# Two graph layers on one core: the second normalisation by scale and shift, and the end of the last batch rearranged

**Profiler page.** How to read it: one execution, slowest core, us unless ns; L and a number is a source line. 1 busy time by engine, 2 the same in 40 slices (tenths; PEclk the granted TensorE clock), 3 DMA queues, 4 the chain that set the end, 5 groups by cost and what they waited for, 6 DMA issues and landing times.

```text
span 316.1 us, 7991 instructions
## 1 busy us (share of the span) xinstructions
PE 306.3 (97%) x2532; PEld 304.4 (96%) x2532; DVE 239.3 (76%) x807; ACT 194.7 (62%) x420; POOL 241.4 (76%) x224
## 2 busy tenths in 40 slices
PE   7999999999999999999999999999999999999991
PEld 7899899999999999999999999999999999999991
DVE  2974888777779777778877777977777897777893
ACT  4465666676667566656666665756766666666550
POOL 2515677878988788897888888788789778888767
PEclk9999999999999999999999999999999999999997
DMA  6500102220122211011121012212101111200013
GB/s 201 170 13 0 36 3 66 68 67 33 37 68 68 68 66 43 24 66 66 66 66 66 34 33 66 66 66 66 44 36 53 66 66 66 66 33 2 33 36 133
DMA packets 10640, 18.43 MB, mean 58 GB/s; under 512 B 1152, under 2 KB 2304, under 8 KB 10624
## 3 DMA queue, kind: packets, MB, share of 16 engines
q1 hardware_dynamic: 10336, 17.96, 17.1%
q10 hardware_dynamic: 288, 0.26, 0.3%
HBM read 9.83 MB, written 8.39 MB: 58 GB/s over the span
## 4 chain that ended last, share of the span: by engine, by line
PE 77%; POOL 10%; issue 6%; DVE 3%; ACT 2%; POOLq 1%; ACTq 0%
POOL x L909 4%; PE ps_h L244 4%; PE ps_h L240 4%; PE ps_h L236 4%; PE ps_x1T L266 4%; PE ps_y L236 4%; PE ps_o L240 4%; PE ps_v L244 4%; PE ps_v L236 4%; PE ps_g L240 4%; PE ps_g L236 4%; PE ps_y L240 4%; PE ps_o L244 4%; PE ps_o L236 4%; PE ps_v L240 4%
## 5 line engine op out<-in xcount | busy, mean ns | idle before, releaser
L909 POOL TENSOR_SCALAR x<-r,mv,rstd 128x256 f32<-128x256 f32 x62 | 75.8, 1233 | 0.0
L892 POOL TENSOR_TENSOR x_l<-x_in,x_h 128x512 fp32r<-128x512 f32 x30 | 39.0, 1301 | 34.9 <-ACT x_h L470 31.8
L701 DVE CUSTOM_DVE_ANT_0 ssq_diag<-ps_ssq,ident 128x128 f32<-128x128 f32 x60 | 15.1, 289 | 52.3 <-PE ps_ssq L329 52.3
L916 POOL TENSOR_TENSOR s_l<-s,s_h 128x512 fp32r<-128x512 f32 x31 | 40.3, 1300 | 17.0 <-ACT s_h L517 14.6
L898 POOL TENSOR_TENSOR xb<-x_in,bias_in 128x512 f32<-128x512 f32 x32 | 41.7, 1305 | 4.3 <-DMA bias_in<-in_L_gnn_bias_dram 2.4
L476 ACT CAST yT_h<-ps_y 128x512 fp32r<-128x512 f32 x31 | 18.2, 586 | 37.6 <-PE ps_y L244 33.2
L490 ACT ACTIVATE x<-r,shift,rstd 128x256 f32<-128x256 f32 x63 | 34.6, 595 | 3.3 <-DVE shift L667 3.1
L505 ACT CAST gT_h<-ps_g 128x512 fp32r<-128x512 f32 x32 | 18.7, 586 | 27.8 <-PE ps_g L244 27.8
L517 ACT CAST s_h<-s 128x512 fp32r<-128x512 f32 x31 | 19.3, 622 | 26.2 <-DVE s L695 26.2
L930 POOL TENSOR_TENSOR fold_l<-fold,fold_h 128x256 fp32r<-128x256 f32 x30 | 22.2, 740 | 15.5 <-ACT fold_h L527 15.5
L236 PE MATMUL ps_rel<-gT_h,x1T_h 128*128 128x256 f32 x126 | 27.8, 301 | 0.0
(11 more groups left out here) (150 smaller groups left out, 995.9 us busy)
## 6 DMA issues: line engine op xcount, KB each, us to landing
x_in<-in_x_dram SPq DMA_DIRECT2D x32, 256.0 KB, 2.7
out_dram<-x SPq DMA_DIRECT2D x31, 256.0 KB, 2.0
w_in<-in_L_gnn_weight_dram SPq DMA_DIRECT2D x1, 256.0 KB, 3.7
wq_in<-in_L_gnn_Wq_dram SPq DMA_DIRECT2D x1, 256.0 KB, 3.8
wk_in<-in_L_gnn_Wk_dram SPq DMA_DIRECT2D x1, 256.0 KB, 3.8
wv_in<-in_L_gnn_Wv_dram SPq DMA_DIRECT2D x1, 256.0 KB, 3.6
adj_in<-in_adj_dram SPq DMA_DIRECT2D x1, 128.0 KB, 2.3
adj_in<-in_adj_dram ACTq DMA_DIRECT2D x1, 128.0 KB, 2.6
```

Source lines behind the costliest of these rows:

```text
L892: nc.gpsimd.tensor_tensor(x_l[b.slot][:], x_in[b.slot][:], x_h[b.slot][:].bitcast(F32), ALU.subtract).then_inc(x_l_ready, 1)
L909: nc.gpsimd.tensor_scalar(x2[b.slot][:, t], r2[b.slot][:, t], mv2[b.slot][:, t, 0:1], rstd2[b.slot][:, t:t + 1], ALU.subtract, ALU.mult).t ...
L916: nc.gpsimd.tensor_tensor(s_l[b.slot][:], s[b.slot][:], s_h[b.slot][:].bitcast(F32), ALU.subtract).then_inc(s_l_ready, 1)
```

**Starting point.**

- median of 3 runs: 318.21 us (317.84 to 319.31)
- the profiled execution: 318.07 us, span 316.1 us
- TensorE busy: 306.3 us, 97%
- VectorE busy: 239.3 us, 76%
- GpSimd busy: 241.4 us, 76%
- ScalarE busy: 194.7 us, 62%
- granted TensorE clock, mean: 0.993

**Reference program.**

```python
def _layernorm(x, axis=-1, eps=1e-05):
    m = jnp.mean(x, axis=axis, keepdims=True)
    v = jnp.var(x, axis=axis, keepdims=True)
    return (x - m) / jnp.sqrt(v + eps)

# layer 0
y = jnp.einsum('nm,bmd->bnd', adj, x)
x = _layernorm(x + jnp.einsum('bnd,do->bno', y, weight) + bias)
# layer 1
q = jnp.einsum('bnd,ed->bne', x, Wq)
k = jnp.einsum('bnd,ed->bne', x, Wk)
v = jnp.einsum('bnd,ed->bne', x, Wv)
rel = jnp.einsum('bnd,bmd->bnm', q, k)
rel = adj.T[None, :, :] * rel
rel = rel / jnp.linalg.norm(rel, axis=2, keepdims=True)
x = _layernorm(x + jnp.einsum('bnm,bmd->bnd', rel, v))
```

**Change tried.** The second normalisation gets the form that the first one has: VectorE computes shift = -mean * rstd (two instructions of 128x1, one for each half), and GpSimd computes r2 * rstd + shift. In the code after the loop the order changes on each engine, the last batch's statistics, square root and reciprocal are done half by half, half 0 of the last batch is normalised on ScalarE and half 1 on VectorE (GpSimd has no part in it any more), the shift of batch B-2 is computed on GpSimd, and the row sums of the last batch's squares are made between the terms of its last product.

```diff
@@ SyncE
-            sp.wait_ge(last_x2_0_ready, 1)
-            sp.dma_start(out_v[B - 1, :, 0], x2[(B - 1) % RING][:, 0]).then_inc(stored[(B - 1) % RING], 16)
+            sp.wait_ge(last_x2_1_ready, 1)
+            sp.dma_start(out_v[B - 1, :, 1], x2[(B - 1) % RING][:, 1]).then_inc(stored[(B - 1) % RING], 16)
@@ TensorE
-            pe.wait_ge(norm_ready, B - 1)
-            pe.wait_ge(sq_ready, B + 1)
-            row_sums(ps_ssq[:, 1, 0:T], (s_sq[last.slot][:, 0], s_sq[last.slot][:, 1]))
...
-            product_half(0, ps_h, *weighed, await_stat_lo=lambda: pe.wait_ge(last_s_l_halves, 2)).then_inc(o_0_done, 1)
+
+            def last_sums_then_await_s_lo():
+                pe.wait_ge(norm_ready, B - 1)
+                pe.wait_ge(sq_ready, B + 1)
+                row_sums(ps_ssq[:, 1, 0:T], (s_sq[last.slot][:, 0], s_sq[last.slot][:, 1]))
+                pe.wait_ge(last_s_l_halves, 2)
+            product_half(0, ps_h, *weighed, await_stat_lo=last_sums_then_await_s_lo).then_inc(o_0_done, 1)
@@ ScalarE
-            std_2(batch(B - 1))
-            act.wait_ge(last_x2_1_ready, 1)
-            act.dma_start(out_v[B - 1, :, 1], x2[last.slot][:, 1]).then_inc(last_stored, 16)
+            for t in range(T):
+                act.wait_ge(mv2_ready, 2 * (B - 1) + 1 + t)
+                nc.scalar.activation(std2[last.slot][:, t:t + 1], mv2[last.slot][:, t, 1:2], ACT.Sqrt,
+                                     bias=eps[:, 0:1]).then_inc(last_std2_halves, 1)
+            act.wait_ge(shift2_ready, B - 1)
+            act.wait_ge(stored[last.slot], 16 * last.uses)
+            nc.scalar.activation(x2[last.slot][:, 0], r2[last.slot][:, 0], ACT.Identity, bias=shift2[last.slot][:, 0:1],
+                                 scale=rstd2[last.slot][:, 0:1]).then_inc(last_x2_0_ready, 1)
+            act.wait_ge(last_x2_0_ready, 1)
+            act.dma_start(out_v[B - 1, :, 0], x2[last.slot][:, 0]).then_inc(last_stored, 16)
@@ VectorE
+            def shift_2(b):
+                dve.wait_ge(rstd2_ready, b.b + 1)
+                for t in range(T):
+                    last = nc.vector.tensor_scalar(shift2[b.slot][:, t:t + 1], mv2[b.slot][:, t, 0:1],
+                                                   rstd2[b.slot][:, t:t + 1], -1.0, ALU.mult, ALU.mult)
+                last.then_inc(shift2_ready, 1)
+
+            def last_variance_2(t):
+                dve.wait_ge(st2_halves, 2 * (B - 1) + 1 + t)
+                nc.vector.bn_aggr(mv2[last.slot][:, t], st2[last.slot][:, t]).then_inc(mv2_ready, 1)
+
+            def last_scale_2(t):
+                dve.wait_ge(last_std2_halves, 1 + t)
+                nc.vector.reciprocal(rstd2[last.slot][:, t:t + 1], std2[last.slot][:, t:t + 1]).then_inc(last_rstd2_halves, 1)
...
                 variance_1(b0)
+                if b4:
+                    shift_2(b4)
...
             statistics_2_half(batch(B - 3), 1)
+            shift_2(batch(B - 4))
 
             last = batch(B - 1)
-            dve.wait_ge(st2_halves, 2 * (B - 3) + 2)
-            variance_2(batch(B - 3))
...
             nc.vector.tensor_tensor(s[last.slot][:, 0], ps_rel[:, 0], adj_w[:, 0], ALU.mult).then_inc(last_s_0_ready, 1)
-            v_lo(batch(B - 1))
-            scale_2(batch(B - 3))
+            dve.wait_ge(st2_halves, 2 * (B - 3) + 2)
+            variance_2(batch(B - 3))
             dve.wait_ge(rel_done, B)
             nc.vector.tensor_tensor(s[last.slot][:, 1], ps_g[:, 1], adj_w[:, 1], ALU.mult).then_inc(s_ready, 1)
+            v_lo(batch(B - 1))
...
+            scale_2(batch(B - 3))
             dve.wait_ge(s_h_ready, B)
...
+            shift_2(batch(B - 3))
             invert_norm(batch(B - 2))
...
             statistics_2_half(batch(B - 2), 0)
+            statistics_2_half(batch(B - 2), 1)
             invert_norm(batch(B - 1))
-            statistics_2_half(batch(B - 2), 1)
+            dve.wait_ge(st2_halves, 2 * (B - 2) + 2)
+            variance_2(batch(B - 2))
...
             residual_2_half(last, 0)
-            dve.wait_ge(st2_halves, 2 * (B - 2) + 2)
-            variance_2(batch(B - 2))
+            scale_2(batch(B - 2))
             statistics_2_half(last, 0)
             dve.wait_ge(o_done, B)
             residual_2_half(last, 1)
-            scale_2(batch(B - 2))
+            last_variance_2(0)
             statistics_2_half(last, 1)
-            dve.wait_ge(st2_halves, 2 * (B - 1) + 2)
-            variance_2(last)
-            scale_2(last)
-
-            dve.wait_ge(rstd2_ready, B)
+            last_scale_2(0)
+            last_variance_2(1)
+            dve.wait_ge(last_rstd2_halves, 1)
+            nc.vector.tensor_scalar(shift2[last.slot][:, 0:1], mv2[last.slot][:, 0, 0:1], rstd2[last.slot][:, 0:1], -1.0,
+                                    ALU.mult, ALU.mult).then_inc(shift2_ready, 1)
+            last_scale_2(1)
             dve.wait_ge(stored[last.slot], 16 * last.uses)
-            nc.vector.tensor_scalar(x2[last.slot][:, 0], r2[last.slot][:, 0], mv2[last.slot][:, 0, 0:1],
-                                    rstd2[last.slot][:, 0:1], ALU.subtract, ALU.mult).then_inc(last_x2_0_ready, 1)
+            dve.wait_ge(last_rstd2_halves, 2)
+            nc.vector.tensor_scalar(x2[last.slot][:, 1], r2[last.slot][:, 1], mv2[last.slot][:, 1, 0:1],
+                                    rstd2[last.slot][:, 1:2], ALU.subtract, ALU.mult).then_inc(last_x2_1_ready, 1)
@@ GpSimd
             def await_layernorm_2(b):
-                pool.wait_ge(rstd2_ready, b.b + 1)
+                pool.wait_ge(shift2_ready, b.b + 1)
...
                 for t in range(T):
-                    nc.gpsimd.tensor_scalar(x2[b.slot][:, t], r2[b.slot][:, t], mv2[b.slot][:, t, 0:1],
-                                            rstd2[b.slot][:, t:t + 1], ALU.subtract, ALU.mult).then_inc(x2_halves, 1)
+                    nc.gpsimd.tensor_scalar(x2[b.slot][:, t], r2[b.slot][:, t], rstd2[b.slot][:, t:t + 1],
+                                            shift2[b.slot][:, t:t + 1], ALU.mult, ALU.add).then_inc(x2_halves, 1)
...
-            await_layernorm_2(batch(B - 2))
-            layernorm_2(batch(B - 2))
-            last = batch(B - 1)
-            pool.wait_ge(rstd2_ready, B)
-            pool.wait_ge(stored[last.slot], 16 * last.uses)
-            nc.gpsimd.tensor_scalar(x2[last.slot][:, 1], r2[last.slot][:, 1], mv2[last.slot][:, 1, 0:1],
-                                    rstd2[last.slot][:, 1:2], ALU.subtract, ALU.mult).then_inc(last_x2_1_ready, 1)
+            before_last = batch(B - 2)
+            pool.wait_ge(rstd2_ready, B - 1)
+            for t in range(T):
+                nc.gpsimd.tensor_scalar(shift2[before_last.slot][:, t:t + 1], mv2[before_last.slot][:, t, 0:1],
+                                        rstd2[before_last.slot][:, t:t + 1], -1.0, ALU.mult,
+                                        ALU.mult).then_inc(before_last_shift2_ready, 1)
+            pool.wait_ge(before_last_shift2_ready, T)
+            pool.wait_ge(stored[before_last.slot], 16 * before_last.uses)
+            layernorm_2(before_last)
```

More of the change, by code:

```diff
@@ L117, in gnn_two_layers @@
         rstd1, rstd2 = ring("rstd1", [P, T]), ring("rstd2", [P, T])
-        shift1 = ring("shift1", [P, T])
+        shift1, shift2 = ring("shift1", [P, T]), ring("shift2", [P, T])
         ssq, norm, inv_norm = ring("ssq", [P, T]), ring("norm", [P, T]), ring("inv_norm", [P, T])
@@ L166, in gnn_two_layers @@
         r2_halves, x1_ready, x2_halves = sem("r2_halves"), sem("x1_ready"), sem("x2_halves")
+        last_std2_halves, last_rstd2_halves = sem("last_std2_halves"), sem("last_rstd2_halves")
         last_x2_0_ready, last_x2_1_ready = sem("last_x2_0_ready"), sem("last_x2_1_ready")
+        before_last_shift2_ready = sem("before_last_shift2_ready")
         st1_halves, st2_halves, mv1_ready, mv2_ready = sem("st1_halves"), sem("st2_halves"), sem("mv1_ready"), sem("mv2_ready")
         std1_ready, std2_ready, rstd1_ready, rstd2_ready = sem("std1_ready"), sem("std2_ready"), sem("rstd1_ready"), sem("rstd2_ready")
-        shift1_ready = sem("shift1_ready")
+        shift1_ready, shift2_ready = sem("shift1_ready"), sem("shift2_ready")
         x_v = x.rearrange("b (p t) d -> b p t d", t=T)
```

**Effect.** Run time went down by 0.53%.

| | before | after |
|---|---|---|
| median of 15 runs | 318.35 us (317.71 to 319.75) | 316.83 us (316.24 to 317.89) |
| the profiled execution | 318.07 us, span 316.1 us | 316.55 us, span 314.6 us |
| last store issued, us in the span | 313.96 | 312.07 |
| from there to the end of the span | 2.1 us | 2.5 us |

The ratio of the times is 0.9947, with a 95% interval of 0.9932 to 0.9962: 0.53% faster, or 1.7 us (1.2 to 2.2). The medians alone differ by 1.5 us, as the spans of the two profiled executions do.

What follows compares the result with a forecast made beforehand. TensorE bounds the loop and GpSimd the end; with GpSimd out, VectorE's chain ends at 312.2 us against 313.93, 1.7 us less. With the stores' 2.14 us unchanged, 318.21 - 1.7 = 316.5 us, range 315.8 to 317.4.

Steps and rivals of the forecast that it cites:

- The loop keeps its time: In the loop, VectorE's two new shifts, 0.33 us a batch, fit into its free 2 us a batch.
- the way to 319.3 us: In the loop, shifts delay TensorE some 0.1 us in each of 28 batches, outweighing the end's gain; no separate chance given.
- GpSimd limits the end: After the loop, six GpSimd normalisations take 7.66 us from 305.06 us; the last batch's half 1 follows, ending at 313.93.
- The faster form: GpSimd's multiply and add takes 0.56 us against 1.28 for subtract and multiply, so batch B-2 is out near 311.5 us.
- a GpSimd form that does not pay: At the end, GpSimd finishes batch B-2 only near 312.9 us; time about 317.6 us; no separate chance given.
- The chain on VectorE is next: At the end, VectorE's 4.75 us from residual at 306.96, plus 0.4 and 0.1 us, finishes half 1 at 312.2 us.
- The stores at the end cost the same: After the last store's issue, the 2.14 us to the end of the span stay unchanged.
- the 0.5% at which the prediction divides its chances: For the whole kernel: faster by over 0.5% 0.53, within 0.5% 0.43, slower by over 0.5% 0.04.

Runs made afterwards that it cites:

- six forms: The changed kernel with another pair of operations in each of the six normalisations GpSimd makes in a turn of the loop; 317.26 us in one run.

**Why the prediction was right.**

**The main cause.** GpSimd's queue of normalisations set the end of the kernel before, and the change takes it out of there, for the greater part because GpSimd multiplies and adds where it had subtracted and multiplied. One such instruction (128x256, float32) went from 1233 to 557 ns, on average of 62 each. With this form alone and the old order at the end, the last store is issued 1.42 us earlier, of 1.89 us with the whole change; the kernel took 317.73 us, 0.9969 of the kernel before (0.9954 to 0.9984), against 0.9947 (0.9932 to 0.9962) with the whole change. With the rearranged end but the old form, it took 318.84 us, a ratio of 1.0003 (0.9985 to 1.002).

**The loop keeps its time: right.** The forecast was that two more small VectorE instructions a batch disappear in VectorE's free time. TensorE is busy for 230.00 of 230 us in both kernels, and the same GpSimd instruction behind the loop (the last `s_l`, a subtraction of 128x512) starts at 303.07 us before and 303.06 us after. From its first to its last turn it takes 276.3 us in both, and also in the kernels with the form alone and with the rearranged end alone. This also disposes of the way to 319.3 us that the prediction named, a delay of 0.1 us in each batch.

**GpSimd limits the end: right, and the trace of before sufficed to see it.** It worked without a pause from 305.06 to 313.93 us, while VectorE had its half at 311.71 us. The faster form was read from a single instruction, a normalisation of 0.56 us in the code after the loop; the 62 of the kernel after bear it out. The last of batch B-2's normalisations was forecast to end near 311.5 us and ends at 311.37 us, though the two shifts that GpSimd computes for it take 0.49 us. For a GpSimd form that does not pay, the prediction had 312.9 us there and 317.6 us for the kernel, 0.6 us less than before. With the old form put back, that batch ends at 313.1 us, counted from that same instruction, and the time shows no gain.

**The chain on VectorE is next: right, with the size 0.15 us off.** 4.75 us from the first residual, plus 0.4 us of shifts in front and 0.1 us for finer steps, gave 312.2 us for the last normalisation. The first residual moved from 306.96 to 307.25 us, 0.3 us, and the last normalisation ends at 312.04 us. ScalarE's half is done before it, at 311.82 us. The last store is issued 1.89 us earlier, against 1.7 forecast. Not all of the 0.3 us is the shifts' own time: with the shifts and the new order but GpSimd's old form the residual starts at 307.14 us, counted from that same instruction. VectorE's subtraction `s_l` for half 0 of the last batch took 0.41 us in that kernel and before, but 0.64 us in the kernel after, and 0.58 and 0.66 us in two others with GpSimd's fast form (the form alone, and TensorE's row sums put back). Why it is longer there was not tried.

**The stores at the end cost the same: this is the term that was mis-sized.** From the last issue to the end of the span it took 2.14 us before and 2.5 us after. The stores of batch B-2 and of both halves of the last batch, 512 KB, were issued at 311.40, 311.85 and 312.07 us, and the DMA engines are 97% busy between 312.3 and 313.8 us, at 336 GB/s. Before, the last half was issued 0.84 us behind the one in front of it, and the DMA share was already down to 0.69 between 314.5 and 315.0 us. With the 256 KB store of batch B-2 left out, the same stretch took 2.3 us, so that store accounts for half of the 0.4 us; the other half stays open. The Trainium skill, "DMA: Bandwidth & Descriptors", section Specifications, gives about 358 GB/s as the limit of one core to HBM. The 336 GB/s lie under it, and the fullest half microsecond, 367 GB/s, lies 3% above it; which limit holds the stores back no run shows.

**How far the number is luck.** Two terms were off in opposite ways: the last issue gained 0.2 us more than forecast and the landing took 0.4 us more. So 1.5 us remain in the profiled span, against 1.7 forecast. The ratio gives 1.7 us, but its interval (1.2 to 2.2) is too wide to tell these apart, and it lies on both sides of the 0.5% at which the prediction divides its chances.

**What each part of the change is worth.** At the last issue the parts add up: 0.43 us earlier with the rearranged end alone, 1.42 us with the form alone, 1.89 us with both. But each part also puts the last stores closer together, and from the last issue to the end it takes 2.4 us with the rearranged end alone, 2.6 us with the form alone and 2.5 us with both, instead of 2.1. So the spans shrink, counted from that same instruction, by 0.1, 0.9 and 1.5 us. The times agree with this within their intervals, which are too wide to show by themselves that the parts do not simply add. The rearranged end moves the last batch off GpSimd, but the batch before stays there, and its store is in front of the last one in SyncE's queue; with the old form that leaves 2.44 us of normalisation, and 0.49 us for the shifts that the new order puts on GpSimd, in the way. Of the steps of the rearrangement one was undone by itself: with TensorE's row sums put back in front of the last product the last store moved by 0.03 us, as VectorE took its residual later than the product was done anyway. The others (scores first on VectorE, the finer steps of the last statistics) were not tried apart.

**What to carry to other kernels.**

Where one engine works without a pause to the end of a kernel whose loop is bound elsewhere, look at the cost of one of its instructions before moving work between engines: here the operations inside one instruction were worth 1.4 us at the last issue and the new order at the end 0.4 to 0.5 us. Take the time of a form from any instruction of that form and shape that the trace already has, even a single one. When several results are made ready earlier and closer together, do not price their stores as before: here the last one landed 0.4 us later.

**What the runs showed of the hardware that was not expected.**

On GpSimd a `tensor_scalar` of 128x256 float32 with two operations takes 1.23 to 1.26 us if one of them is a subtraction, and 0.56 to 0.57 us if they are a multiplication and an addition. The order of the two does not matter, nor whether the subtracted operand is a column with stride one or two. The Trainium skill, "GPSIMD Engine Reference", section 3.1, gives 1.03 cycles an element, bound by the ports, for a loop body with k up to 2, and a bound by instruction slots above that. It does not say what k counts. If k is the number of operations, all six forms have two and would take the same time, and the trace does not agree. Between two full tensors the subtraction costs nothing extra: on 128x512 both `s_l`, a subtraction, and `xb`, an addition, take 1.30 us. On VectorE the same normalisation with a subtraction took 0.41 us for 128x256 before and after, and 0.52 and 0.56 us in the kernels with the rearranged end alone and with the form alone.

The small pair of 128x1 shifts takes 0.49 us on GpSimd and 0.33 us on VectorE.
